# Router attention with a carried running maximum, and its 1,024 gathers written out on GpSimd

## The edit

The router's attention becomes one function, `edge_sums`. It no longer finds the maximum of a whole run first: each edge is weighed against the maximum of its run so far (`rise`), and the running sums are scaled down by exp(old maximum - new maximum) (`fade`) as a scan goes along; the last edge of a run then holds sum and maximum together, and one gather of 24 columns instead of 20 fetches both. So only the destination's score is scattered, and that needs nothing of the edges: its 98 transfers are issued by GpSimd at the start of `expert_outputs`. The 1,024 gathers follow them there, written out without a loop, each straight from `src` to its columns of `rows`, and ScalarE has no part in them. The node's own edge is merged at the end, in `choose_experts`. The sort in the mixing layer is packed into one chunk less (three exchanges in a slot instead of two, in the local part), and VectorE's last chunks there are in loops.

```diff
-    SLOTS, LOCAL, SEP, PIECES = 6, 5, 32, 7
+    SLOTS, LOCAL, SEP, PIECES = 6, 4, 32, 7
...
-                if n % 2 == 0:
+                if n % 3 == 0:
...
-def edge_weights(nc, K, c, name, cols, H, table, width, sorted_keys, start, count, asn, adn, mn, scratch,
-                 arena, beside):
+def edge_sums(nc, K, name, cols, H, F, table, sorted_keys, start, count, adn, fill, rsum, arena, beside):
...
+        def place(pool):
+
+            for b in range(NB):
+                nc.gpsimd.indirect_dma_start(fill, bass.IndirectOffsetOnAxis(ap=starti[:, b:b + 1], axis=0),
+                                             adn[:, b, :], None, bounds_check=NPOS - 1, oob_is_err=False)\
+                    .then_inc(placed, 16)
+
+        beside(place, (table, W, src[:, :], rows[:, :, 0:W], cols, HALF))
...
+                sp.wait_ge(placed, 16 * NB)
+                sp.dma_start(ad, fill.rearrange("(p c) w -> p c w", p=P)).then_inc(spread_in, 16)
...
-        gather_columns(nc, name + "n", maxd, H, endi[:, :], mn[:, :, :], NB, 7)
+                    m = nc.vector.tensor_tensor_scan(rise[:, :, h], first[:, :], rows[:, :, h], LOW, ALU.add, ALU.max)
...
+                for h in range(H):
+                    nc.vector.scalar_tensor_tensor(out=rise[:, :, h], in0=fade[:, :, 0], scalar=carry[:, h:h + 1],
+                                                   in1=rise[:, :, h], op0=ALU.add, op1=ALU.max).then_inc(risen, 1)
...
+                link(tt(score, score, ad, ALU.add))
+                tt(lifted, rise, ad, ALU.add).then_inc(weighed, 1)
+                link(stt(out=score, in0=score, scalar=SLOPE, in1=score, op0=ALU.mult, op1=ALU.max))
+                dve.wait_ge(weighed, 1)
+                link(stt(out=lifted, in0=lifted, scalar=SLOPE, in1=lifted, op0=ALU.mult, op1=ALU.max))
+                tt(score, score, lifted, ALU.subtract).then_inc(weighed, 1)
+                link(tt(fade[:, 1:cols, :], lifted[:, 0:cols - 1, :], lifted[:, 1:cols, :], ALU.subtract))
+                link(tt(carrym[:, :], carrym[:, :], ad[:, 0, :], ALU.add))
+                link(stt(out=carrym[:, :], in0=carrym[:, :], scalar=SLOPE, in1=carrym[:, :], op0=ALU.mult, op1=ALU.max))
+                link(tt(fade[:, 0, :], carrym[:, :], lifted[:, 0, :], ALU.subtract))
+                tt(fade, fade, over_heads(first[:, :]), ALU.add).then_inc(faded, 1)
+                dve.wait_ge(exp_ready, 1)
+                msg = rows[:, :, H:W].rearrange("p c (h d) -> p c h d", h=H)
+                for h in range(H):
+                    m = tt(msg[:, :, h, :], msg[:, :, h, :], rows[:, :, h:h + 1].to_broadcast([P, cols, D]), ALU.mult)
+                link(m)
+                dve.wait_ge(fade_ready, 1)
+                kept = lifted
+                for h in range(H):
+                    m = nc.vector.tensor_tensor_scan(kept[:, :, h], fade[:, :, h], fade[:, :, h], 1.0, ALU.mult, ALU.min)
+                for f in range(W):
+                    m = nc.vector.tensor_tensor_scan(rows[:, :, f], fade[:, :, head_of(f)], rows[:, :, f], 0.0,
+                                                     ALU.mult, ALU.add)
+                link(m)
+                link(nc.vector.tensor_copy(last[:, 0:W], rows[:, cols - 1, 0:W]))
+                link(nc.vector.tensor_copy(factor[:, 0:H], kept[:, cols - 1, :]))
+                link(nc.vector.tensor_copy(factor[:, H:W].rearrange("p (h d) -> p h d", h=H),
+                                           kept[:, cols - 1, :].unsqueeze(2).to_broadcast([P, H, D])))
...
+                act.wait_ge(weighed, 2)
+                nc.scalar.activation(score, score, ACT.Exp).then_inc(exp_ready, 1)
+                act.wait_ge(faded, 1)
+                nc.scalar.activation(fade, fade, ACT.Exp).then_inc(fade_ready, 1)
...
+                    m = nc.vector.scalar_tensor_tensor(out=rows[:, :, f], in0=lifted[:, :, head_of(f)],
+                                                       scalar=carry[:, f:f + 1], in1=rows[:, :, f],
+                                                       op0=ALU.mult, op1=ALU.add)
...
+                sp.dma_start(rsum.rearrange("(p c) w -> p c w", p=P), rows[:, :, :]).then_inc(stored, 16)
+        gather_columns(nc, name + "g", rsum, X, endi[:, :], sums, NB, 7)
...
-            scatter_columns(nc, f"{name}s{q}", d, FW, starti[:, :], v, NB, 7, NPOS - 1)
...
-                for i in range(NCH):
-                    step(i, i == NCH - 1)
+                at = order.chunks
+                for i in range(at + 1):
+                    step(i, False)
+                with loop(dve, at + 1, at + 3) as i:
+                    step(i, False, True)
+                step(at + 3, False)
+                with loop(dve, at + 4, at + 6) as i:
+                    step(i, False, True)
+                step(NCH - 1, True)
...
+                high = sums[:, :, H + F:2 * H + F]
+                link(tt(lifted[:, :, :], high, asn[:, 0:NB, :], ALU.max))
+                for t, q in ((lifted[:, :, :], lifted[:, :, :]), (own[:, :, :], asn[:, 0:NB, :]), (old[:, :, :], high)):
+                    link(tt(t, q, adn[:, 0:NB, :], ALU.add))
+                    link(stt(out=t, in0=t, scalar=SLOPE, in1=t, op0=ALU.mult, op1=ALU.max))
+                for t in (own, old):
+                    link(tt(t[:, :, :], t[:, :, :], lifted[:, :, :], ALU.subtract))
+                    dve.sem_inc(score_ready, 1)
...
+                link(tt(den[:, :, :], old[:, :, :], sums[:, :, 0:H], ALU.mult))
+                link(tt(den[:, :, :], own[:, :, :], den[:, :, :], ALU.add))
...
+                link(tt(heads(agg[:, :, :]), heads(hn[:, 0:NB, :]), spread(own), ALU.mult))
+                link(tt(heads(sq[:, :, :]), heads(sums[:, :, H:H + F]), spread(old), ALU.mult))
+                link(tt(agg[:, :, :], agg[:, :, :], sq[:, :, :], ALU.add))
...
-                gather.issue(pool)
+                place(pool)
+                table, _, idx, out, cols, _ = gather
+                for u in range(cols):
+                    nc.gpsimd.indirect_dma_start(out[:, u, :], None, table,
+                                                 bass.IndirectOffsetOnAxis(ap=idx[:, u:u + 1], axis=0))\
+                        .then_inc(rows_in, 16)
+                pool.wait_ge(rows_in, 16 * cols)
...
-                        if e < advances:
-                            gather.advance(act, i * AHEAD + e)
...
-                with loop(act, 0, GSTEPS) as i:
-                    step(i, AHEAD, False)
-                left = gather.pairs - 1 - GSTEPS * AHEAD
-                step(GSTEPS, left, GSTEPS == NCH - 1)
-                if GSTEPS + 1 < NCH - 1:
-                    with loop(act, GSTEPS + 1, NCH - 1) as i:
-                        step(i, 0, False)
-                if GSTEPS < NCH - 1:
-                    step(NCH - 1, 0, True)
-                for h in range(2):
-                    gather.take(act, h, gather.pairs - 1)
+                with loop(act, 0, NCH - 1) as i:
+                    step(i, False)
+                step(NCH - 1, True)
```

More of the change, by code:

```diff
@@ L489, in count_below @@
             link(nc.vector.tensor_reduce(below[:, a:b], less, AX.X, ALU.add))
+        assert self.PIECES < 2 * self.SLOTS
         dve.wait_ge(self.firsts_in, 16)
@@ L500, in vector @@
                 link(ts(at[:, :], below[:, :], float(SEP), None, ALU.mult))
-            yield
-        for _ in range(2 * self.SLOTS - 1):
-            yield
+            if piece % 2:
+                yield
+        yield
+        yield
+        yield
         dve.wait_ge(self.seps_in, 16 * NB)
@@ L515, in vector @@
             yield
-        for _ in range(2 * self.SLOTS - 2):
+        for _ in range(self.SLOTS - 2):
             yield
@@ L591, in _, with carry_over @@
                 gather.issue(pool)
[L594 to L612, removed]
-                    for h in range(2):
[L614 to L632, removed]
+def carry_over(nc, K, name, last, factor, op0, op1, initial, out, width):
     with Ctx(nc, name) as c:
@@ L645, in _ @@
                 link = Link(dve, ch)
-                nc.vector.tensor_copy(both[:, 0:width], anyfirst[:, 0:1].to_broadcast([P, width])).then_inc(spread, 1)
+                nc.vector.tensor_copy(both[:, 0:width], factor).then_inc(spread, 1)
                 dve.wait_ge(turned, 1)
@@ L662, in _ @@
                 nc.tensor.transpose(op[:, 0:width], state[0:width, :], K["ident"][0:width, 0:width]).then_inc(back, 1)
[L665 to L672, removed]
-def edge_weights(nc, K, c, name, cols, H, table, width, sorted_keys, start, count, asn, adn, mn, scratch,
-                 arena, beside):
-    maxd, fills = scratch
-    FW = fills[0].shape[1]
-    together = len(fills) == 1
-    NPOS = P * cols
[L685 to L701, removed]
@@ new lines, in edge_sums @@
+def edge_sums(nc, K, name, cols, H, F, table, sorted_keys, start, count, adn, fill, rsum, arena, beside):
+    W, D, X = H + F, F // H, 2 * H + F
+    NPOS = P * cols
+    with Ctx(nc, name) as c:
```

(138 more changed lines are left out.)

105 lines of the change are left out of this document (5 added, 100 removed).

## The program it belongs to

```python
h = (x_flat @ W_gat).reshape(M, HEADS, NUM_EXPERTS)
a_src = (h * att_src).sum(-1)
a_dst = (h * att_dst).sum(-1)
e = jax.nn.leaky_relu(a_src[src] + a_dst[dst], negative_slope=0.2)
e_max = jax.ops.segment_max(e, dst, num_segments=M)
ee = jnp.exp(e - e_max[dst])
denom = jax.ops.segment_sum(ee, dst, num_segments=M)
alpha = ee / (denom[dst] + 1e-16)
msg = h[src] * alpha[:, :, None]
agg = jax.ops.segment_sum(msg, dst, num_segments=M).reshape(M, HEADS * NUM_EXPERTS) + b_gat
scores = _layernorm(agg, ln_gamma, ln_beta).reshape(M, HEADS, NUM_EXPERTS).mean(1)
...
for ei in range(NUM_EXPERTS):
    g = jnp.where(topk_i == ei, w, 0.0).sum(-1)
    hh = jax.nn.gelu(x @ W1[ei] + b1[ei], approximate=False)
    out = out + g[..., None] * (hh @ W2[ei] + b2[ei])
```

## The kernel as it stood

| | |
|---|---|
| time, median of 3 executions (lowest, highest) | 13310.62 us (13301.01, 13327.96) |
| profiled execution: its time, its span | 13320.59 us, 13319.0 us |
| busy over the span: PE, PEld, DVE, ACT, POOL | 7586.9, 4533.0, 6080.4, 3345.7, 5172.4 us |
| 10400 to 10800 us (experts): PE busy, granted PE clock | 299.38 of 400 us, 0.83 |
| 12130 to 12385 us (experts, last chunks): PE busy, granted clock | 232.37 of 255 us, 0.94 |
| 12400 to 12700 us (router's edges): PE, DVE, POOL busy | 20.34, 26.38, 172.15 of 300 us |

### Profiler output for the unedited kernel

One profiled execution on the slowest core, in us unless ns is written; L12 is line 12 of the kernel. 1 busy time (PEld: TensorE's weight loads), 2 busy tenths in 40 slices (PEclk: granted clock), 3 DMA queues, 4 the chain that ended last, 5 costly groups with the idle time before them and its releaser, 6 DMA issues. The chain is left out here.

```text
span 13319.0 us, 120481 instructions
## 1 busy us (share of the span) xinstructions
PE 7586.9 (57%) x22829; PEld 4533.0 (34%) x22829; DVE 6080.4 (46%) x16973; ACT 3345.7 (25%) x7484; POOL 5172.4 (39%) x5435
## 2 busy tenths in 40 slices
PE   0255555555556999996745555555552777778300
PEld 0232222222223555553522222222222444445200
DVE  8855555555555333331355555555568211111146
ACT  0032322232322333332323333333331222222000
POOL 0055555555540000003255555555540455553421
PEclk9566666666667999998866666666665788888655
DMA  1143333333343000002333333333334211111016
GB/s 49 57 113 82 84 83 83 83 83 83 84 81 89 10 13 13 9 15 13 66 101 84 84 84 85 84 84 86 84 64 123 53 37 37 36 37 41 20 46 233
DMA packets 605276, 897.72 MB, mean 67 GB/s; under 512 B 207770, under 2 KB 459638, under 8 KB 603594
## 3 DMA queue, kind: packets, MB, share of 16 engines
q0 software_dynamic: 240448, 568.49, 18.1%
q1 hardware_dynamic: 324472, 287.11, 6.9%
q10 hardware_dynamic: 39954, 38.50, 0.8%
HBM read 737.65 MB, written 168.85 MB: 68 GB/s over the span
## 5 line engine op out<-in xcount | busy, mean ns | idle before, releaser
L1182 PE MATMUL g1sm_sump<-k_arena,g1sm_to 128*128 128x264 f32 x3712 | 1618.0, 566 | 1504.0 <-DVE g_acc L1341 846.1
L1182 PE MATMUL g0sm_sump<-k_arena,g0sm_to 128*128 128x260 f32 x3712 | 1605.7, 568 | 1522.8 <-DVE g_acc L1341 979.3
L1078 POOL DMA_INDIRECT k_arena<-htab,g1sm_src x1856 | 1798.6, 969 | 1409.2 <-PE g1sm_sump L1182 859.5
L1078 POOL DMA_INDIRECT k_arena<-htab,g0sm_src x1856 | 1796.5, 968 | 1371.1 <-PE g0sm_sump L1182 770.9
L1327 DVE TENSOR_TENSOR k_arena<-k_arena 128x256 f32<-128x256 f32 x3712 | 1518.7, 410 | 680.7 <-issue 588.5
L1182 PEld LDWEIGHTS g0sm_sump<-k_arena,g0sm_to 128*128 128x128 f32 x3712 | 846.0, 266 | 2227.9 <-issue 1870.0
L1182 PEld LDWEIGHTS g1sm_sump<-k_arena,g1sm_to 128*128 128x128 f32 x3712 | 837.6, 263 | 2228.3 <-issue 1680.9
L568 POOL DMA_INDIRECT f_rows<-rtab,f_idxs x1024 | 967.1, 944 | 852.5 <-ACT f_idxs L547 536.9
L2301 PE MATMUL f_yp<-k_arena 128*128 128x256 f32 x3200 | 868.0, 418 | 445.5 <-issue 410.8
L1341 DVE TENSOR_TENSOR g_acc<-g_acc,g0sm_sump 128x260 f32 x1856 | 776.2, 418 | 751.5 <-issue 655.2
L1341 DVE TENSOR_TENSOR g_acc<-g_acc,g1sm_sump 128x264 f32 x1856 | 782.2, 421 | 569.6 <-issue 441.2
(11 more groups left out here) (451 smaller groups left out, 8649.3 us busy)
## 6 DMA issues: line engine op xcount, KB each, us to landing
z<-k_arena SPq DMA_DIRECT2D x100, 512.0 KB
gs_zs<-z SPq DMA_DIRECT2D x49, 1024.0 KB
k_arena<-htab,g0sm_src POOLq DMA_INDIRECT x1856
k_arena<-htab,g1sm_src POOLq DMA_INDIRECT x1856
f_x<-x SPq DMA_DIRECT2D x50, 512.0 KB
f_rows<-rtab,f_idxs POOLq DMA_INDIRECT x1024
htab<-g1nt_rows POOLq DMA_DIRECT2D x50, 272.0 KB, 2.8
htab<-g0nt_rows POOLq DMA_DIRECT2D x50, 264.0 KB, 2.8
```

What stands on the lines that cost most here:

```text
L1078: nc.gpsimd.indirect_dma_start(slot[a][:, u, :], None, table, bass.IndirectOffsetOnAxis(ap=src[a][:, u:u + 1], axis=0)).then_inc(landed[a] ...
L1182: nc.tensor.matmul(sump[u % BANKS][:, 0:W], to[u // LOT % RING][:, u % LOT, :], slot[a][:, u, 0:W], start=True, stop=True).then_inc(summed, 1)
```

## Forecast, written ahead of the run

Experts and then the router's attention, one after the other behind a barrier, were taken to set the end: 450 us less in the first, 270 in the second; 13311 - 450 - 270 = 12590 us, 12440 to 12860 in 8 of 10 cases.

## Measured

Change in run time: +3.7%.

The changed kernel takes 13813.82 us (median of 8; 13799.05 to 13825.83), against 13314.55 us before (median of 8; 13301.01 to 13327.96): 1.0374 times as long, 95% interval 1.0363 to 1.0385. It is slower by 499 us.

A forecast was written before the change was run, and what follows sets the result against it.

The forecast's parts named there:

- Without ScalarE's 15 us and the stalls of TensorE behind them I take 64 us for a chunk meanwhile: Experts: 64 us a chunk while GpSimd issues, 56 afterwards; about 1,580 us instead of about 2,030, 450 us less.
- competing transfers that would stay: Experts beside the gathers: 15 us a chunk put down to transfers competing with the gathers, expected to remain.
- the router's attention after the experts, 270 us less: After the experts: 307 us of VectorE's waits go, about 15 us of load stays, about 20 us work added.
- the wait for the maxima: Router's attention: one of two 98-column gathers through staging goes; VectorE's idle time for such a gather taken as 158.3 us.
- the load of the scattered scores: Router's attention: this load stays after the scatter moves under the experts, partly under scans, some 15 us.
- GpSimd's own time: Beside the experts: 98 scatters and 1,024 gathers at 0.98 + 0.30 us, 1,440 us, without asking ScalarE.
- issues held up by the transfers: GpSimd beside the experts: 1,122 issues at 2.2 us take 2,470 us, kernel 13480; slower had chance 0.03.
- The milder rival: Experts: chunk stays 86 us while GpSimd issues; experts 1,905 us, kernel 12915; no chance of its own given.

## Review

### Why the prediction was wrong

The prediction was 12590 us, within 12440 to 12860, with faster as near certain. Measured were 13813.82 us, slower by 499 us.

**The main cause.** GpSimd's transfers with indices, issued without a pause, nearly stopped TensorE. In the 1,545 us in which the 1,122 transfers (98 scatters, 1,024 gathers) were issued TensorE did 601 matmuls, three chunks: in the steady part it began 286 instructions in 400 us, one every 1.4 us, where it did 1,430 matmuls in 400 us after the gathers. Experts and gathers ran practically one after the other: the experts took 2706.5 us instead of 1935.1, from the square root that ScalarE takes in the first chunk to that in the last. With one thing added, that GpSimd waits for the experts' progress before each 12 transfers, TensorE did 1,087 matmuls in 400 us instead of 143 and the kernel took 12831.25 us, 0.964 of before. With the gathers in a loop but without pauses it took 13843.75 us, and with plain transfers in the place of the gathers 12623.47 us (13384.2 us for the kernel before beside it), so the written-out code and the stream of transfers are not the cause. What in a transfer with indices holds TensorE's instructions back is not shown.

**The step that failed: "Without ScalarE's 15 us and the stalls of TensorE behind them I take 64 us for a chunk meanwhile".** In this step the experts and GpSimd's transfers overlap, and a chunk takes 64 us while GpSimd issues. It measured 1,545 / 3 = 515 us. Before the change a chunk took 86 us beside the gathers and 56 without them. Of these 30 us I took 15, ScalarE's waiting for rows, as a loss to be saved, and put the other 15 down to competing transfers that would stay (that leaves 71 us; the 7 us below it were put down to further stalls of TensorE without a row that shows them). Competing transfers were not the price: with plain transfers in the gathers' place TensorE did 1,931 matmuls in 540 us, which at 200 a chunk is 56 us a chunk. The rows of before spoke otherwise too. The first one below, GpSimd's waiting for ScalarE, is from the waits of the kernel before, 10400 to 12060 us (total, times, longest); the second, TensorE's matmuls beginning late with nothing shown that they wait for, is from the same view of the kernel after, 10500 to 11800 us:

```profile
POOL f_rows L568 <- ACT f_idxs L547: 479.6, 39, 18.4
```

```profile
PE f_yp L2229 <- issue: 553.5, 234, 21.2
```

GpSimd's 479.6 us of waiting for ScalarE looked idle, and were the pauses in which TensorE got its pace back. In the same view of the kernel before, TensorE's matmuls of the second layer waited 372.7 us for nothing shown, in 229 pieces. Windows of 5 us over one burst of gathers of the kernel before show when: no loss in the first 20 us, then 2 matmuls in 5 us. A loss that sets in only after some time of uninterrupted work cannot be scaled by the number of transfers.

**The term that held: the router's attention after the experts, 270 us less.** Measured from the square root of the last chunk to the end, 256.5 us less (987.0 to 730.5), and 257.7 us less when the gathers were put back through ScalarE. One wait of VectorE for a gather of 98 columns is left, 163.6 us, against 158.3 before; the waits for the maxima and the scatter are gone. The forecast took 158.3 us, the wait for the gather of the sums, as the size of the wait for the maxima; that one, VectorE's idle time ahead of the line after that gather, was 143.2 us in the kernel before:

```profile
L788 DVE TENSOR_SCALAR re_tmpn<-re_has 128x98 f32<-128x98 f32 x1 | 0.2, 213 | 143.2 <-PEq L50 143.2
```

So 148.8 + 143.2 = 292.0 us of waits went, not 307. VectorE showed no wait for the load of the scattered scores, for which 15 us stood in the sum, and was busy 443.0 us in this stretch instead of 406.5, where 20 us more were forecast. These last two errors nearly cancel, so the term is a little more exact than its parts.

**GpSimd's own time.** 1,440 us were forecast for 1,122 transfers and 1,545 measured: a gather took 1,045 ns instead of the 944 of before, and 944 again when GpSimd waited before each 12 transfers.

**The rivals.** For the slower side I named issues held up by the transfers, at 2.2 us each, which gave 13480 us. The kernel did end slower, but by another way: GpSimd was hardly held up (1,545 us for 1,122 transfers are 1.38 us each), TensorE was. The milder rival, a chunk that stays at 86 us while GpSimd issues, 12915 us, was far too mild.

**Taking ScalarE out was not the fault.** With the pauses and without ScalarE the kernel took 12831.25 us, 337 us less than with the gathers put back through ScalarE (13168.56 us). Part of that is the scatters, which had pauses only in the first; how much was not measured.

### What to carry to other kernels

When an engine waits between bursts of work, look at what its neighbours do at the end of a burst before taking the wait out; compare the first and the last microseconds of one burst, not the mean. Where GpSimd issues many transfers with indices beside matmuls, issue them in short lots tied to the progress of the matmuls: with 12 at a time the matmul rate here was 7.6 times that without pauses, though still 0.76 of that with no transfers (1,087 against 1,430 in 400 us). An average pace with a disturbance in it is no bound on the pace when the disturbance never stops.

### What the runs showed of the hardware

- While GpSimd issued transfers with indices without a pause, TensorE began one instruction every 1.4 us (286 in 400 us beside gathers, 72 in 100 us beside scatters), with the DMA engines busy only 0.03 to 0.12 of the time and the granted clock at the 1.2 GHz level. Gathers written out or in a loop did alike. Plain transfers of the same size left it at 1,931 matmuls in 540 us. The Trainium skill's page "SBUF — State Buffer", section "Who interferes with whom", says that DMA never contends with a compute engine. The plain transfers here agree with it (TensorE busy 540 of 540 us beside 977 of them); for those with indices TensorE's instructions began late, and the page has no reason for that.
- The slow pace outlasts the transfers. In the changed kernel the last gather ended at 11888.5 us, TensorE began 12 instructions in the 17 us from 11890 to 11907 us with the DMA engines at 0.00, and it was back at pace at 11910.4 us, 22 us after that gather. After the burst of the kernel before that ended at 11902.9 us it was back at 11906.7 us, 4 us later. What it waits for in that time is not shown.
- One VectorE operation with per-row scalars lasted 845.47 us, against a median of 0.41 us, while GpSimd filled SBUF without a pause; it ended as the fills ended. The Trainium skill's page "SBUF — State Buffer", section "Who interferes with whom", says that a VectorE operation in one of its two-port modes and a GpSimd operation block each other for a whole instruction. The trace agrees that VectorE waited for GpSimd, though for hundreds of fills in a row and not for one; it does not show which mode the operation ran in.
